# Adding the experts' results into the output by a scatter that accumulates

### What is the reference?

```python
def gnn(h, adj, a):
    e = leaky_relu(h @ a[:D] + (h @ a[D:]).T, negative_slope=0.2)
    att = softmax(where(adj > 0, e, -9e15), axis=1)
    return att @ h

def ffn(x):
    topk_logits, topk_idx = top_k(x @ Wr + br, 2)
    gates = softmax(topk_logits, axis=1)
    combine = zeros((T, E)).at[arange(T)[:, None], topk_idx].add(gates)
    out = 0
    for e in range(E):
        out = out + combine[:, e:e + 1] * (relu(x @ W1[e] + b1[e]) @ W2[e] + b2[e])
    return out

x = x + gnn(layernorm(x), adj, a)      # x1 in the kernel
x = x + ffn(layernorm(x))
```

### What was edited?

1. Before the results are scattered, the first part of `expert_rows` is filled with `x1` and the second with zeros, by three more transfers from the SyncE queue. The result scatter then adds to what the row holds, where it overwrote before. VectorE's final work is one addition of the two parts for each piece in place of two.
2. The tokens of tiles 4 and 5 get their slots in two batches of one tile in place of one batch of two.
3. The 22 scatters into `padded_rows` are listed one by one. Step 5 issues three of them (four before), steps 6, 7, 8, 9, 10: 1, 3, 3, 2, 4 (before 0, 4, 0, 4, 4). Steps 11 to 13 keep two each.

```diff
-        BATCHES = ((0, 2), (2, 4), (4, 6)) + tuple((v, v + 1) for v in range(6, NT))
+        BATCHES = ((0, 2), (2, 4)) + tuple((v, v + 1) for v in range(4, NT))
         PLACE_AT = {v1 + 2: b for b, (v0, v1) in enumerate(BATCHES)}
-        SCATTER_AT = {5: (0, 1), 7: (2, 3), 9: (4, 5), 10: (6, 7), 11: (8,), 12: (9,), 13: (10,)}
+        SCATTER_AT = {5: ((0, 0), (0, 1), (1, 0)), 6: ((1, 1),), 7: ((2, 0), (2, 1), (3, 0)), 8: ((3, 1), (4, 0), (4, 1)),
+                      9: ((5, 0), (5, 1)), 10: ((6, 0), (6, 1), (7, 0), (7, 1)), 11: ((8, 0), (8, 1)), 12: ((9, 0), (9, 1)),
+                      13: ((10, 0), (10, 1))}
...
             attention_steps(step)
             for k in range(NT + 3, WPAIRS):
                 load_weights(k, 2 * k)
+            sp.wait_ge(idle_ready, 1)
+            sp.dma_start(y_dram[NP:2 * NP, :].rearrange("(p t) d -> p t d", p=P),
+                         idle_bf[:, 0:2 * D].bitcast(F32).unsqueeze(1).to_broadcast([P, NT, D])).then_inc(y_made, 16)
+            sp.wait_ge(mv2_ready, NT)
+            first_rows = y_dram[0:NP, :].rearrange("(p t) d -> p t d", p=P)
+            sp.dma_start(first_rows[:, 0:NT - 1, :], x1[:, 0:NT - 1, :]).then_inc(y_made, 16)
+            sp.dma_start(first_rows[0:LAST, NT - 1, :], x1[0:LAST, NT - 1, :]).then_inc(y_made, 16)
...
-                for v in SCATTER_AT.get(t, ()):
+                for v, k in SCATTER_AT.get(t, ()):
...
-                    scatter(v)
+                    scatter(v, k)
...
             with pool.If(general < 1):
+                pool.wait_ge(y_made, 48)
...
                     pool.indirect_dma_start(y_dram, bass.IndirectOffsetOnAxis(ap=dst_i[:, m:m + 1], axis=0),
-                                            y_rows[:, m % OUTS, :], None).then_inc(y_out[m % OUTS], 16)
+                                            y_rows[:, m % OUTS, :], None, compute_op=ALU.add).then_inc(y_out[m % OUTS], 16)
...
                     dve.wait_ge(y2_in[g], 32)
                     m = rows_of(t0)
-                    rows = x1[0:m, t0:t1, :]
-                    link(dve.tensor_tensor(rows, rows, y2[0:m, 0, t0:t1, :], ALU.add))
-                    dve.tensor_tensor(rows, rows, y2[0:m, 1, t0:t1, :], ALU.add).then_inc(sums_done[g], 1)
+                    dve.tensor_tensor(x1[0:m, t0:t1, :], y2[0:m, 0, t0:t1, :], y2[0:m, 1, t0:t1, :],
+                                      ALU.add).then_inc(sums_done[g], 1)
```

More of the change, by code:

```diff
@@ L263, in gat_moe @@
         SUMS = [(0, 4), (4, 8), (8, NT - 1), (NT - 1, NT)]
+        y_made = sem("y_made")
         y2_in = [sem(f"y2_in{i}") for i in range(len(SUMS))]
@@ L463, in _, with scatter @@
                                pattern=[[1, P]], channel_multiplier=-1).then_inc(const_made, 1)
-            def scatter(u):
+            def scatter(u, k):
                 n = rows_of(u)
                 pool.wait_ge(slots_ready, batch_of(u) + 1)
-                for k in range(2):
-                    pool.indirect_dma_start(padded, bass.IndirectOffsetOnAxis(ap=slots2[0:n, u, k:k + 1], axis=0),
-                                            rows2[0:n, u, 0:ROW], None).then_inc(scattered, 16)
+                pool.indirect_dma_start(padded, bass.IndirectOffsetOnAxis(ap=slots2[0:n, u, k:k + 1], axis=0),
+                                        rows2[0:n, u, 0:ROW], None).then_inc(scattered, 16)
             def step(t, par):
@@ L1051, in _ @@
             with dve.If(general > 0):
+                dve.wait_ge(y_made, 48)
                 dve.tensor_tensor(g_diff[:, :], rows2[:, :, TOP0 + 1], rows2[:, :, TOP0], ALU.subtract).then_inc(g_diff_ready, 1)
```

### Where does the old version spend its time?

How to read it: one execution, slowest core, us unless ns; L and a number is a source line. 1 busy time by engine, 2 the same in 40 slices (tenths; PEclk the granted TensorE clock), 3 DMA queues, 4 the chain that set the end, 5 groups by cost and what they waited for, 6 DMA issues and landing times.

```text
span 180.3 us, 3845 instructions
## 1 busy us (share of the span) xinstructions
PE 143.8 (80%) x1254; PEld 125.5 (70%) x1255; DVE 130.9 (73%) x461; ACT 81.1 (45%) x174; POOL 79.2 (44%) x102
## 2 busy tenths in 40 slices
PE   6499597999987999994608999999989999996000
PEld 2163486988976889883503998989979999995000
DVE  4777999599999699754500999798768888884053
ACT  0239998999885986621001223333323333332000
POOL 2581007011475853788730046464535556456200
PEclk9969999999999999997557999999999999999755
DMA  4999998948646999111117999988998010101275
GB/s 118 276 394 419 366 336 243 305 144 272 180 133 165 264 316 320 37 49 53 53 27 200 297 320 307 293 273 268 302 298 259 29 47 29 49 29 44 58 285 148
DMA packets 38612, 36.08 MB, mean 200 GB/s; under 512 B 2872, under 2 KB 35424, under 8 KB 38590
## 3 DMA queue, kind: packets, MB, share of 16 engines
q1 hardware_dynamic: 32272, 29.40, 53.2%
q0 software_dynamic: 1984, 3.81, 6.3%
q10 hardware_dynamic: 4334, 2.59, 5.2%
HBM read 28.84 MB, written 6.94 MB: 198 GB/s over the span
## 4 chain that ended last, share of the span: by engine, by line
PE 42%; issue 17%; POOL 14%; DVE 12%; DMA 11%; ACT 2%; POOLq 0%; SPq 0%; DVEq 0%; ACTq 0%
PE bank L797 15%; PE bank L787 15%; POOL padded_rows L469 10%; POOL rstd L477 4%; PE bank L717 3%; DMA x_sb<-in_x_dram 3%; DVE low L966 3%; DVE soft L942 3%; PE bank L805 2%; DMA padded_rows<-rows 2%; DMA pT<-expert_rows 2%; PE bank L776 2%; DMA adj_sb<-padded_rows 2%; PE bank L640 1%; DMA expert_rows<-relu_s,dst_i 1%
## 5 line engine op out<-in xcount | busy, mean ns | idle before, releaser
L494 POOL DMA_INDIRECT expert_rows<-relu_s,dst_i x36 | 34.6, 961 | 41.2 <-ACT relu_s L594 39.6
L1029 DVE TENSOR_SCALAR hidden<-bank,b1T 128x96 f32<-128x96 f32 x128 | 34.6, 312 | 17.7 <-PE bank L787 14.4
L797 PE MATMUL bank<-hidden,w_ring 128*128 128x96 f32 x256 | 39.0, 275 | 0.2 <-DVE soft L1044 0.2
L787 PE MATMUL bank<-pT,w_ring 128*128 128x96 f32 x256 | 37.7, 270 | 0.6 <-ACT pT L586 0.3
L717 PE MATMUL bank<-hx,pT 128*128 128x129 f32 (+1 forms) x242 | 33.0, 282 | 2.8 <-ACT pT L554 2.8
L787 PEld LDWEIGHTS bank<-pT,w_ring 128*128 128x128 f32 x256 | 33.5, 191 | 1.2 <-issue 1.2
L797 PEld LDWEIGHTS bank<-hidden,w_ring 128*128 128x128 f32 x256 | 33.7, 192 | 0.4 <-issue 0.4
L717 PEld LDWEIGHTS bank<-hx,pT 128*128 128x128 f32 (+1 forms) x242 | 28.7, 187 | 5.1 <-ACT pT L554 4.7
L469 POOL DMA_INDIRECT padded_rows<-rows x22 | 27.0, 1228 | 6.3 <-issue 6.3
L594 ACT ACTIVATE relu_s<-bank,gate 128x128 f32<-128x128 f32 x36 | 13.2, 368 | 32.1 <-PE bank L805 32.1
L477 POOL TENSOR_TENSOR rstd<-ve,neg_half 128x1 f32<-128x1 f32 (+1 forms) x11 | 9.4, 859 | 35.0 <-DVE ve L956 34.9
(11 more groups left out here) (110 smaller groups left out, 172.8 us busy)
## 6 DMA issues: line engine op xcount, KB each, us to landing
w_ring<-in_L_ffn_W_dram SPq DMA_DIRECT2D x64, 256.0 KB, 4.8
adj_sb<-in_adj_dram SPq DMA_DIRECT2D x10, 677.0 KB, 6.1
padded_rows<-w_ring SPq DMA_DIRECT2D x1, 2394.0 KB, 16.0
adj_sb<-padded_rows ACTq DMA_DIRECT2D x1, 1396.5 KB, 10.6
adj_sb<-padded_rows SPq DMA_DIRECT2D x1, 598.5 KB, 6.8
expert_rows<-relu_s,dst_i POOLq DMA_INDIRECT x36
x_sb<-in_x_dram SPq DMA_DIRECT2D x2, 256.0 KB, 4.4
pT<-expert_rows SPq DMA_DIRECT2D x2, 256.0 KB, 3.9
```

The lines of the kernel that those rows point to most:

```text
L494: pool.indirect_dma_start(y_dram, bass.IndirectOffsetOnAxis(ap=dst_i[:, m:m + 1], axis=0), y_rows[:, m % OUTS, :], None).then_inc(y_out[m ...
L787: last = pe.matmul(h_bank[k][:, c * CAP:(c + 1) * CAP], w1_ring[:, s, c * P:(c + 1) * P], xT[:, at:at + CAP], start=True, stop=True)
L797: last = pe.matmul(y_bank[k][:, 0:CAP], w2_ring[:, s, c, :], hidden[:, e % 4, c, 0:CAP], start=(c == 0), stop=(c == HC - 1))
L1029: dve.tensor_scalar(hidden[:, e % 4, c, 0:CAP], h_bank[e % 2][:, c * CAP:(c + 1) * CAP], b1T[:, c, e:e + 1], 0.0, ALU.add, ALU.max).then_i ...
```

### How long did it take before?

| | value |
|---|---|
| median time of three runs | 184.43 us |
| time of the profiled execution | 182.11 us |
| its span | 180.3 us |
| TensorE matmul busy | 143.8 us (80%) |
| VectorE busy | 130.9 us (73%) |
| ScalarE busy | 81.1 us (45%) |
| GpSimd busy | 79.2 us (44%) |
| granted TensorE clock, mean | 0.921 of full |
| last scatter of `padded_rows` issued | 90.78 us |
| load of the sorted rows issued | 94.85 us |
| last scatter of `expert_rows` issued | 166.93 us |
| both parts of `expert_rows` being loaded | from 169.22 us |

### Did it help?

The edit cost 1.2% of the run time.

The changed kernel takes 185.63 us as the median of 20 runs (183.4 to 189.29), the kernel before 184.4 us (181.87 to 187.2, 20 runs). The ratio of the comparable runs is 1.0117, with a 95% interval of 1.0081 to 1.0153. Executions more than 1.5% above the fastest of the same kernel, most of them with a lower granted TensorE clock, are left out of the ratio on both sides, which is why it isn't the quotient of the medians. The change makes the kernel slower by about 2.2 us.

What follows compares the result with a forecast made beforehand. The prediction took GpSimd's queue to set the order at the attention's end and TensorE the pace in the expert stage; -1.5 +0.3 +1.3 -1.7 = -1.6 us gave 182.8 us from 184.43, between 179.3 and 187.

Steps and rivals of the forecast that it cites:

- The step that failed: Expert stage: TensorE sets the pace, GpSimd idles 41.2 us; accumulating scatter's landing hidden by four buffers except the last, +1.3 us.
- strongest rival: Expert stage: accumulating scatter much dearer, 2.2 us for each of 36, outruns TensorE; about 193 us; slower by over 2%: 0.17.
- The last landing: End of expert stage: the last accumulating scatter's landing, 2.22 us on the chain, takes 1.3 us more.
- The scatters spread over the steps: End of attention: two scatters in step 9 shorten GpSimd's queue about 2.5 us; last scatter 1.5 us earlier.
- the extra slot batch: Attention: gives VectorE perhaps 0.3 us more to do.
- a last rstd behind a queue of scatters: End of attention: last rstd waits 2.2 us behind scatters of steps 9 and 10; about 1.2 us comes back.
- The additions that went: Kernel's end: one of two rows of additions goes, 1.9 us; some 1.7 us of it should reach the end.
- The transfers that fill the rows: Transfers of x1 and zeros fall where queues are mostly empty and nobody waits for them; no time in the sum.

### Why was the prediction wrong?

The forecast was 182.8 us, 1.6 us faster; the kernel became 1.17% (about 2.2 us) slower. The time of 185.63 us lies within the stated 179.3 to 187.

**The main cause is the length of the accumulating scatter on GpSimd.** With the addition a result scatter holds GpSimd for 1.56 us where a plain one took 0.96, and with the 0.30 us between two of them one can go every 1.865 us. Scaled rows for a scatter come every 1.79 us on average (102.78 to 165.55 us for 36 tiles, with plain scatters), and every 1.67 us from tile 16 on (133.81 to 165.55 us). So GpSimd, which idled 41.2 us beside these scatters before, falls behind. At tile 16 (tiles of result rows are counted from 0 to 35), after a gap of 2.74 us between two tiles' rows, it has caught up once more: the scatter starts 0.65 us after the scaling of its rows began. From there the delay grows to 4.03 us at the last tile, against 1.03 before. The first result scatter to the last take 66.13 us in place of 62.73. TensorE wasn't slowed: its work ends at 165.37 us, 0.5 us earlier than before. With the addition taken out of the 36 scatters and all else kept, these are 62.64 us again; with it in the first 24 alone, 62.83, and the kernel is faster than before (ratio 0.9895, 0.9833 to 0.9957). With it in the last four alone they are 64.06 us.

**The step that failed** is the one that said GpSimd idles in the expert stage and the accumulating scatter is hidden by four buffers except for its last landing. It priced the read of the row in the transfer, as 1.3 us once, and put what the addition costs GpSimd at nothing, where the runs show 0.60 us more for each of the 36 scatters. The 112 more packets for each come with it; that they are what the 0.60 us go into isn't shown. The idle time of 41.2 us looks like 1.14 us for each scatter, more than the 0.60 that came on top. But 12.1 us of it lie ahead of the first scatter, which leaves 0.83 for each of the other 35, and 0.30 of these pass between two scatters even when the next rows wait. What could be filled is 0.53 us for each, less than 0.60. The forecast's strongest rival, a dearer scatter of 2.2 us that outruns TensorE's pace and ends at about 193 us, is what happened in kind: the scatter took 1.56 us, one went every 1.865 us, and it cost 3.4 us and not 10.

**The last landing** was forecast at 1.3 us more and measured 1.1 (3.39 us from the last issue to the load in place of 2.29). With the addition in the last scatter alone it is 3.35 us: the longer landing comes with that one scatter and not with the queue before it.

**The scatters spread over the steps** were forecast at -1.5 us, with +0.3 for the extra slot batch. Both together measured -2.3 us: the first rstd to the last scatter of sorted rows took 63.48 us before and 61.16 after, and 61.17 with this part of the change alone, which makes the kernel faster (ratio 0.9861, 0.9769 to 0.9953). The mechanism, a last rstd behind a queue of scatters, was right, and so was its size: of the 2.2 us by which that rstd was late, 1.2 came back, as forecast. Behind it nothing was gained (7.55 us from the last rstd to the last scatter before, 7.54 after), and the 0.3 us for the extra slot batch don't show. The other 1.1 us had no term in the forecast: the last variance itself comes 1.1 us earlier, counted from the first (52.68 us after it in place of 53.80). Before, ScalarE had also waited 2.5 us for the rstd of tile 5 and 1.8 us for that of tile 9; in the changed kernel these waits are 1.0 us and none. That such waits had held the attention back is likely but not shown, since no run tells the list of scatters from the smaller batches.

**The additions that went** were forecast at -1.7 us and brought 0.4: from the first load's issue to the end 10.68 us in place of 11.08. The forecast took VectorE's eight additions for the path. The last small piece of 74 tokens is not in before 7.6 us after the first load's issue. Before, VectorE's double additions filled the time up to then (the last pair began 7.57 us after the issue, with no idle time ahead of it); now VectorE idles 1.43 us ahead of the piece, and only the second addition of that last pair, 0.3 us, is saved. With the stores held back until all was loaded the piece was as late, 7.58 us, so the stores don't delay it. While it is all that is left, only 0.14 of the transfer engines' time is used; that this low rate makes it late fits, but no run changed it.

**The sum** of what was measured is -2.3 + 0.4 + 3.4 + 1.1 - 0.4 = +2.2 us. The 0.4 is the stretch from the last sorted scatter to the first result scatter, which lay between 13.35 and 15.71 us in eight profiles, and isn't explained by the change. Two misses nearly cancel, by luck: 1.1 us too little for the scatters spread over the steps, 1.3 us too much for the additions. What turned the sign of the sum is the 3.4 us of the expert stage.

**The transfers that fill the rows** were forecast to cost nothing. Up to the last scatter of sorted rows it takes 61.16 us with them and 61.17 with the new order of scatters alone; from there to the first result scatter a kernel with them and with additions in the last four tiles only took 13.35 us, where the kernel before took 13.42. Both bear the forecast out.

### What carries over to other kernels?

An accumulating scatter costs time on the engine that issues it, not in the queue alone: compare its period (here 1.865 us, against 1.265 for a plain one) with the pace at which rows arrive, at the end of the stage above all, because a backlog there can no longer drain. When idle time is to hide more work, take off first what lies ahead of the first instruction and what passes between any two. With additions in the first 24 tiles alone these were free; the output needs them in all 36, so that kernel shows a cause and is no version to use. Before pricing removed work as saved time, look at whether its engine idles before the last piece once the work is gone.

### What did the runs show of the hardware?

- An indirect scatter of 128 rows of 512 bytes takes 0.96 us of GpSimd plain and 1.56 us with an addition, makes 112 packets more (6016 for 1984 over 36 scatters), and lands 1.1 us later (3.32 us after its issue in place of 2.22). With the addition, its time on GpSimd hardly varied (1557 to 1640 ns over 36 scatters), under full load of the transfer engines and beside nearly idle ones.
- The end of the expert stage follows from ready times and one period. With the times at which the rows were ready under plain scatters and 1.865 us for each, a last issue 3.3 us later is worked out for 36 accumulating scatters and 1.4 us for the last four; 3.5 and 1.4 were measured (66.13 and 64.06 us against 62.64).
- A load of 37 KB over 74 partitions ran at 42 GB/s for two such loads at once, with 0.14 of the engines' time used, where loads over 128 partitions ran at 340 to 412 GB/s just before it.
- The granted clock came back from 0.50 to 1.00 as the expert work began in six profiles and 4 to 6 us later in two. The stretch that holds this was 13.35 to 14.01 us long in the six and 15.21 and 15.71 us in the two; what decides it stays open.
